# An adaLN block on eight cores: less filler ahead of modulation, the weights' splits dealt out anew, and the attention gate's columns fetched and formed ahead of the others

### Which function is being tuned?

```python
def block(x, c, ...):                      # x: 4 x 1024 x 256, per core one 1024 x 256
    mod = (silu(c) @ wmod).reshape(4, 6, 1, 256)
    sa, ca, ga, sb, cb, gb = (mod[:, i] for i in range(6))
    ga = (2 * (ga >= 0) - 1) * maximum(abs(ga), 0.25)
    gb = (2 * (gb >= 0) - 1) * maximum(abs(gb), 0.25)
    h = layernorm(x) * (1 + ca) + sa
    q, k = rope(silu(h @ Wq)), rope(silu(h @ Wk)); v = h @ Wv        # 16 heads of 16
    out = (tril(q @ k.T)) @ v                                        # linear attention, no softmax
    out = out * sigmoid(h @ Wg1 @ Wg2)
    x = x + ga * ((layernorm(out) * ln_w + ln_b) @ Wo)
    h = layernorm(x) * (1 + cb) + sb
    a = gelu(h @ input_patterns.T).mean(tokens)                      # 2048; keep the top 256
    p = gelu(top(a) @ process_input_weights.T)                       # 1024; keep the top 128
    o = gelu(softmax(top(p)) @ process_values @ output_input_weights.T)   # 2048; keep the top 256
    return x + gb * (top(o) @ output_patterns)                       # one row for all tokens
```

### Which lines change?

The order of the work at the beginning is altered, in four places. Fillers: 12 ahead of the first transposes, 5 behind them and 6 behind the modulation become 8, none and 6. Key weights: their two halves are rounded on ScalarE and VectorE where ScalarE rounded both; VectorE's rounding of the query weights comes behind its copies of the modulation. Value weights: rounded by ScalarE behind the first SiLU, their low part formed on GpSimd; the first tile's value products come behind its rotated transposes, where they were ahead of them. Modulation: the attention gate's 256 columns have a transfer of their own and are formed alone in step 3 as four quarters of 64 columns in four partition groups, spread by one matmul; the other three rows are fetched last, multiplied at the end of step 3, and copied and turned in step 4, and their gate is formed after the last attention step. Declarations of semaphores and the shifted columns of the constants are left out of the diff.

```diff
--- before.py
+++ after.py
...
-CONST = P + 4
-IDLE_FIRST = 12
-IDLE_SECOND = 5
-IDLE_THIRD = 6
+CONST = P + 8
+IDLE_FIRST = 8
+IDLE_SECOND = 6
...
@@ -539,14 +538,15 @@
             for i, w in enumerate((wq, wk)):
                 sp.dma_start(w_raw[:, :, i * E:(i + 1) * E], w.rearrange("(k p) n -> p k n", p=P)).then_inc(wqk_in[i], 16)
             sp.dma_start(x_all[:, 1:2, :], x_rows[:, 1:2, :]).then_inc(x_in[0], 16)
+            sp.dma_start(first_sb[:, CONST:FIRST], first_c[:, CONST:FIRST]).then_inc(trig_in, 16)
             sp.dma_start(w_raw[:, :, 2 * E:WCOLS], wvg.rearrange("(k p) n -> p k n", p=P)).then_inc(wvg_in, 16)
-            sp.dma_start(first_sb[:, CONST:FIRST], first_c[:, CONST:FIRST]).then_inc(trig_in, 16)
+            sp.dma_start(x_all[:, 2:4, :], x_rows[:, 2:4, :]).then_inc(x_in[1], 16)
+            sp.dma_start(wmod_sb[:, :, FREE:FREE + E], wmod_rows[:, :, FREE:FREE + E]).then_inc(wmod_gate_in, 16)
             sp.dma_start(wg2_raw[:], wg2).then_inc(wg2_in, 16)
-            sp.dma_start(wmod_sb[:, :, FREE:6 * E], wmod_rows[:, :, FREE:6 * E]).then_inc(wmod_rest_in, 16)
-            sp.dma_start(x_all[:, 2:4, :], x_rows[:, 2:4, :]).then_inc(x_in[1], 16)
             sp.dma_start(later_sb[:], later_c).then_inc(sel_in, 16)
             sp.dma_start(wo_raw[:], wo.rearrange("(k p) n -> p k n", p=P)).then_inc(wo_in, 16)
             sp.dma_start(x_all[:, 4:NT, :], x_rows[:, 4:NT, :]).then_inc(x_in[2], 16)
+            sp.dma_start(wmod_sb[:, :, FREE + E:6 * E], wmod_rows[:, :, FREE + E:6 * E]).then_inc(wmod_rest_in, 16)
...
             sp.wait_ge(out_ps, NT)
+            sp.wait_ge(gates_ready, 3)
...
@@ -625,6 +626,9 @@
                     pool.tensor_tensor(h_lo[:, t % 2], hT[:, t % 2], h_hi[:, t % 2].bitcast(F32), ALU.subtract).then_inc(h_lo_ready, 1)
                     if t == 0:
                         x_power(1)
+                        pool.wait_ge(wk0_wv_hi_ready, 2)
+                        pool.tensor_tensor(w_lo[:, :, QK:WCOLS], w_raw[:, :, QK:WCOLS], w_hi[:, :, QK:WCOLS].bitcast(F32),
+                                           ALU.subtract).then_inc(wv_lo_ready, 1)
...
@@ -715,9 +719,7 @@
                     last.then_inc(hT_ready, 1)
                     if t == 0:
                         act.wait_ge(wqk_in[1], 16)
-                        act.activation(w_hi[:, :, E:QK], w_raw[:, :, E:QK], ACT.Copy).then_inc(wk_hi_ready, 1)
-                        act.wait_ge(wvg_in, 16)
-                        act.activation(w_hi[:, :, QK:WCOLS], w_raw[:, :, QK:WCOLS], ACT.Copy).then_inc(wv_hi_ready, 1)
+                        act.activation(w_hi[:, 0, E:QK], w_raw[:, 0, E:QK], ACT.Copy).then_inc(wk0_wv_hi_ready, 1)
...
@@ -782,6 +784,9 @@
                 if t is not None:
                     act.wait_ge(qk_ps, t + 1)
                     act.activation(ps_qk[:, :], ps_qk[:, :], ACT.Silu).then_inc(silu_ready, 1)
+                    if t == 0:
+                        act.wait_ge(wvg_in, 16)
+                        act.activation(w_hi[:, :, QK:WCOLS], w_raw[:, :, QK:WCOLS], ACT.Copy).then_inc(wk0_wv_hi_ready, 1)
...
 
             pe.wait_ge(idle_set, 1)
             run_idle(IDLE_FIRST)
-            def rest_of_modulation():
-
-                pe.wait_ge(wmod_rest_in, 16)
+            def gate_of_attention():
+
+
+                pe.wait_ge(wmod_gate_in, 16)
                 pe.wait_ge(mod_zeroed, 1)
                 for k in range(KT):
                     for c in range(4):
-                        at = FREE + c * E
-                        last = mm(ps_f[0][32 * c:32 * c + B, 0:E], silu_c[:, k, :], wmod_sb[:, k, at:at + E],
+                        at = FREE + c * CH
+                        last = mm(ps_f[0][32 * c:32 * c + B, 0:CH], silu_c[:, k, :], wmod_sb[:, k, at:at + CH],
                                   k == 0, k == KT - 1)
                 last.then_inc(mod_ps, 1)
 
-            def spread_gates():
+            def spread_gate():
 
 
                 pe.wait_ge(sel_in, 16)
-                pe.wait_ge(gates_ready, 1)
+                pe.wait_ge(gates_ready, 2)
+                mm(ps_f[1][:, E:2 * E], selrows, gate_step[:]).then_inc(gates_ps, 1)
+
+            def rest_of_modulation():
+
+                pe.wait_ge(wmod_rest_in, 16)
+                pe.wait_ge(mod_zeroed, 2)
+                for k in range(KT):
+                    for c in range(1, 4):
+                        at = FREE + c * E
+                        last = mm(ps_f[1][32 * c:32 * c + B, 0:E], silu_c[:, k, :], wmod_sb[:, k, at:at + E],
+                                  k == 0, k == KT - 1)
+                last.then_inc(mod_ps, 1)
+
+            def turn_modulation():
+
+                pe.wait_ge(mod_rows_ready, 2)
+                pe.wait_ge(wo_ga_ready, 1)
                 for k in range(KT):
                     last = pe.transpose(ps_f[1][:, k * P:(k + 1) * P], mod_rows[:, k * P:(k + 1) * P], ident)
                 last.then_inc(modT_ps, 1)
-                mm(ps_f[1][:, E:2 * E], selrows[0:B, :], gate_rows[0:B, :]).then_inc(gates_ps, 1)
 
             def fold_norm():
 
@@ -977,6 +999,18 @@
                                   t == 0 and chunk == 0 and k == 0, True)
                 last.then_inc(state_ps[chunk], 1)
 
+            def values(t):
+
+                if t == 0:
+                    pe.wait_ge(wk0_wv_hi_ready, 2)
+                    pe.wait_ge(wv_lo_ready, 1)
+                pe.wait_ge(h_lo_ready, t + 1)
+                wait(pe, v_ready, t)
+                wait(pe, tg_ready, t)
+                for i, (h, w, k) in enumerate(terms):
+                    last = mm(ps_v[:, 0:E + HD], h[:, t % 2, k, :], w[:, k, QK:WCOLS], i == 0, i == len(terms) - 1)
+                last.then_inc(v_ps, 1)
+
             def qk_terms(t, first_term, end):
                 for i in range(first_term, end):
                     h, w, k = terms[i]
@@ -986,20 +1020,19 @@
             pe.wait_ge(const_in, 16)
             pe.wait_ge(xh_ready, 1)
             turn(xh[:, 0, :], KT).then_inc(xT_ps, 1)
-            run_idle(IDLE_SECOND)
-            pe.wait_ge(silu_c_ready, 1)
+            pe.wait_ge(silu_c_ready, 2)
             for k in range(KT):
                 pe.wait_ge(wmod_in[k], 16)
                 for c in range(4):
                     last = mm(ps_s[1][:, c:c + 1], wmod_sb[:, k, c * P:(c + 1) * P], silu_c[:, k, :], k == 0 and c == 0, k == KT - 1)
             last.then_inc(mod_ps, 1)
-            run_idle(IDLE_THIRD)
+            run_idle(IDLE_SECOND)
 
             terms = [(h, w, k) for h, w in ((h_hi, w_hi), (h_lo, w_hi), (h_hi, w_lo)) for k in range(KT)]
             for step in range(STEPS):
 
                 if step == 4:
-                    spread_gates()
+                    spread_gate()
 
 
                 t = tiles(step, 2)
@@ -1011,16 +1044,8 @@
 
 
                 t = tiles(step, 3)
-                if t is not None:
-                    if t == 0:
-                        pe.wait_ge(wv_hi_ready, 1)
-                        pe.wait_ge(w_ready, 3)
-                    pe.wait_ge(h_lo_ready, t + 1)
-                    wait(pe, v_ready, t)
-                    wait(pe, tg_ready, done(step - 1, 3))
-                    for i, (h, w, k) in enumerate(terms):
-                        last = mm(ps_v[:, 0:E + HD], h[:, t % 2, k, :], w[:, k, QK:WCOLS], i == 0, i == len(terms) - 1)
-                    last.then_inc(v_ps, 1)
+                if t:
+                    values(t)
 
 
                 t = tiles(step, 4)
@@ -1042,13 +1067,15 @@
                     wait(pe, qkT_ready, t)
                     wait(pe, hT_ready, done(step, 2))
                     turn(qk_rot[:, t % 3, :], 2 * KT).then_inc(qkT_ps, 1)
+                    if t == 0:
+                        values(t)
 
 
                 t = tiles(step, 2)
                 if t is not None:
                     if t == 0:
-                        pe.wait_ge(wq_hi_ready, 1)
-                        pe.wait_ge(wk_hi_ready, 1)
+                        pe.wait_ge(wk0_wv_hi_ready, 1)
+                        pe.wait_ge(wq_wk1_hi_ready, 2)
                     pe.wait_ge(h_hi_ready, t + 1)
                     wait(pe, rot_ready, t)
                     qk_terms(t, 0, 2)
@@ -1073,6 +1100,7 @@
 
 
                 if step == 4:
+                    turn_modulation()
                     fold_norm()
 
 
@@ -1080,7 +1108,7 @@
 
 
                 if step == 3:
-                    rest_of_modulation()
+                    gate_of_attention()
 
 
                 t = tiles(step, 2)
@@ -1124,6 +1152,10 @@
                     if t == 0:
                         pe.wait_ge(wg2_steps, 4)
                     mm(ps_v[:, 0:E], g_T[:], wg2_x[:]).then_inc(gate_ps, 1)
+
+
+                if step == 3:
+                    rest_of_modulation()
 
 
                 ffn(step, 3)
@@ -1235,6 +1267,7 @@
             for k in range(2):
                 last = pe.transpose(ps_t[:, k * P:(k + 1) * P], part[:, k * P:(k + 1) * P], ident)
             last.then_inc(pa_ps, 1)
```

(82 more changed lines are left out.)

### What did one profiled run look like?

The page is one execution under the profiler, slowest core; times in us unless marked ns, Lnnn a source line. Parts: engine busy times, 40 slices in busy tenths (PEclk is TensorE's granted clock), DMA queues, the critical chain, the costliest instruction groups (busy, mean ns, idle before and its releaser), DMA issues.

```text
span 174.5 us, 4564 instructions; the slowest of 8 cores (172.7 to 174.5 us)
## 1 busy us (share of the span) xinstructions
PE 163.3 (94%) x1726; PEld 117.9 (68%) x1726; DVE 108.2 (62%) x365; ACT 88.9 (51%) x253; POOL 41.7 (24%) x76
## 2 busy tenths in 40 slices
PE   6986999989999999999999999999989998999990
PEld 2544488868898989787888888888835434344560
DVE  4159797989899998984251507400267656647632
ACT  3047545867977979695736565445521003702100
POOL 5032101816372827434216410000000000000000
PEclk9999699999999999999999999999999999999999
DMA  5999943030403030221000000000599902894004
GB/s 124 227 301 324 375 123 120 6 120 4 120 4 120 4 124 14 112 73 51 0 0 0 0 4 2 0 0 0 133 257 352 336 14 76 283 337 150 6 4 120
DMA packets 10886, 19.29 MB, mean 111 GB/s; under 512 B 1216, under 2 KB 7920, under 8 KB 10480
## 3 DMA queue, kind: packets, MB, share of 16 engines
q1 hardware_dynamic: 10576, 18.92, 34.8%
q10 hardware_dynamic: 288, 0.07, 0.2%
HBM read 18.47 MB, written 0.52 MB: 109 GB/s over the span
## 4 chain that ended last, share of the span: by engine, by line
PE 73%; DMA 11%; DVE 9%; issue 2%; ACT 2%; POOL 1%; DVEq 0%; SPq 0%; ACTq 0%
PE ps_f L857 30%; DMA wp_over<-wp_t 11%; PE ps_o L857 10%; PE ps_s L857 8%; PE ps_v L857 7%; PE ps_qk L857 7%; PE ps_t L932 4%; PE ps_t L857 3%; PE ps_f L932 2%; DVE high L1651 2%; PE ps_v L1109 1%; DVE qk_rot L1418 1%; DVE rope_s L1561 1%; DVE ps_qk L1581 1%; DVE low_ge L1639 1%
## 5 line engine op out<-in xcount | busy, mean ns | idle before, releaser
L691 ACT ACTIVATE ps_f<-ps_f 128x512 f32<-128x512 f32 x31 | 18.1, 583 | 20.8 <-PE ps_f L857 20.8
L857 PE MATMUL ps_f<-h_hi,pat_hi 128*128 128x512 f32 x62 | 24.6, 397 | 0.0
L857 PE MATMUL ps_f<-h_hi,pat_lo 128*128 128x512 f32 x62 | 24.2, 391 | 0.0
L857 PE MATMUL ps_f<-h_lo,pat_hi 128*128 128x512 f32 x62 | 24.2, 390 | 0.0
L857 PE MATMUL ps_t<-filler,ones_b 128*128 128x512 bf16 (+1 forms) x66 | 17.9, 358 | 0.0
L596 POOL TENSOR_TENSOR rstd<-var_eps,nhalf 128x1 f32<-128x1 f32 x16 | 8.8, 551 | 26.8 <-DVE var_eps L1301 26.8
L857 PEld LDWEIGHTS ps_f<-h_hi,pat_lo 128*128 128x128 f32 x62 | 11.6, 188 | 2.5
L857 PEld LDWEIGHTS ps_f<-h_hi,pat_hi 128*128 128x128 f32 x62 | 11.6, 188 | 2.4
L857 PEld LDWEIGHTS ps_f<-h_lo,pat_hi 128*128 128x128 f32 x62 | 11.7, 188 | 2.2
L1376 DVE TENSOR_TENSOR blocks<-ps_s,later_sb 128x512 f32<-128x512 f32 x16 | 10.2, 681 | 0.5 <-PE ps_s L857 0.5
L713 ACT ACTIVATE hT<-ps_t,modT 128x128 f32<-128x128 f32 x16 | 6.5, 457 | 7.9 <-DVE modT L1347 6.6
(11 more groups left out here) (254 smaller groups left out, 389.9 us busy)
## 6 DMA issues: line engine op xcount, KB each, us to landing
wp_own<-wp_t SPq DMA_DIRECT2D x7, 512.0 KB, 3.9
wp_over<-wp_t SPq DMA_DIRECT2D x1, 2560.0 KB, 12.9
pat_raw<-pat_t SPq DMA_DIRECT2D x1, 2048.0 KB, 9.9
wp_over<-wp_t SPq DMA_DIRECT2D x1, 2048.0 KB, 19.2
outpat_sb<-outpat SPq DMA_DIRECT2D x1, 2048.0 KB, 16.6
wmod_sb<-wmod SPq DMA_DIRECT2D x1, 1024.0 KB, 9.7
wout_sb<-wout_t SPq DMA_DIRECT2D x1, 1024.0 KB, 10.0
wmod_sb<-wmod SPq DMA_DIRECT2D x2, 256.0 KB, 4.1
```

The costliest lines, as they stand in the source:

```text
L691: act.activation(group_bank(n)[:, :], group_bank(n)[:, :], ACT.Gelu, accum_out=acc[:, b, j, half:half + 1]).then_inc(gelu_done, 1)
L857: return pe.matmul(out_ap, lhsT, rhs, start=start, stop=stop, skip_group_check=True)
```

### How fast was the old version?

| | us |
|---|---|
| measured, median of 3 runs (lowest to highest) | 176.7 (175.81 to 177.99) |
| the profiled execution: its own time | 176.31 |
| its span on the slowest core (all cores 172.7 to 174.5) | 174.5 |
| TensorE busy | 163.3 (94%) |
| VectorE busy | 108.2 (62%) |
| ScalarE busy | 88.9 (51%) |
| GpSimd busy | 41.7 (24%) |

### What happened to the run time?

New time over old: 1.0127, so slower.

The changed kernel took 178.68 us (median of 4 runs, 178.47 to 178.94) against 177.34 us of the kernel before beside it. The ratio is 1.0127 with a 95% interval of 1.0078 to 1.0175: slower by 1.3%, about 2.2 us. The ratios in this document are estimated from the executions in the faster of the chip's two states alone, so they are not the quotients of the medians, which take in all executions. The prediction had 176.0 us.

What follows compares the result with a forecast made beforehand. The first 20 us hang on the first tile; later TensorE is nearly full. A 1.4 us earlier first rotated tile, mostly spent again, leaves about 0.7 us of 176.7: 176.0 us predicted, range 174.4 to 177.6.

Steps and rivals of the forecast that it cites:

- Modulation was to end 1.5 to 1.9 us earlier with fewer fillers: Start of the kernel: eight fillers instead of seventeen let modulation, which ended at 9.66 us, end 1.5 to 1.9 us earlier.
- the prediction's own way to the other side: Fewer fillers start modulation and first projections at half clock, and step 4's added work adds to that: 177.6 us.
- The first SiLU was to start 1.3 us earlier: First tile: SiLU, before at 13.33 us, gains 1.3 us, limited by VectorE's key-weight work and key weights landing about 9.1 us.
- The value weights' low part was to go to GpSimd and take 0.72 us off VectorE: Between first SiLU and rotation: moving this 0.72 us of VectorE work brings 0.15 us more, first rotated tile 1.4 us earlier.
- The evictions were to come 1.4 us later and the second SiLU still 0.6 us earlier: ScalarE evicts first-tile values before keys and queries, whose evictions end about 1.4 us later; second SiLU gains only about 0.6 us.
- the rest's return: Three quarters of the modulation's rest, 1.81 us before, return behind the gate's matmul, at clock 1.0 instead of 0.67.
- Step 4 was to take on a copy and two transposes, and what is left at 30 us to reach the end: One 0.42 us copy and two transposes move onto step 4; the gain left at 30 us, about 0.7 us, reaches the end.

### Why was the prediction wrong?

**The measured outcome and its main cause.** The kernel became slower by 1.27% (ratio 1.0127, 1.0078 to 1.0175), where a gain of about 0.7 us was forecast. By the point estimates more than half of the loss is one part of the change: the first tile's value products, moved behind the transposes of its rotated queries and keys, together with the value weights' late rounding. Put alone into the kernel before, that part gave 177.55 us against 176.00, a ratio of 1.0071 (1.0032 to 1.0110). With the value weights and values alone put back as before, the changed kernel starts the third tile's rotated transposes at 35.61 us in the mean of eight cores, instead of 37.37 (35.56 in the kernel before).

It acts twice. First by order: TensorE makes the values only after a wait for VectorE's rotation, and ScalarE evicts them (1.5 us, 20.16 to 21.61 us on core 0) ahead of the keys and queries, which the head products need, and ahead of the next SiLU. Below is core 6, which had full clock (2.4 GHz) from 15 to 25 us in both kernels, first before, then after:

```profile
14.30 0.49 PE L857 MATMUL ps_v<-w_hi,h_hi 128*128 128x272 f32 x2 [0.24 <-issue]
...
15.67 1.11 ACT L735 ACTIVATE v_bd<-ps_v 64x128 f32<-64x128 f32 x4
16.50 0.66 PE L932 MATMUL ps_t<-first_sb,qk_rot 128*128 128x128 f32 x4 [1.21 <-DVE qk_rot L1418]
...
17.20 0.84 ACT L762 ACTIVATE keo<-ps_t,first_sb 128x256 f32<-128x256 f32 x2 [0.41 <-PE ps_t L932]
...
19.75 0.58 ACT L784 ACTIVATE ps_qk<-ps_qk 128x512 f32<-128x512 f32 x1 [0.71 <-PE ps_qk L857]
```

```profile
15.51 0.66 PE L954 MATMUL ps_t<-first_sb,qk_rot 128*128 128x128 f32 x4 [1.81 <-DVE qk_rot L1463]
15.92 0.50 PE L862 MATMUL ps_v<-w_hi,h_hi 128*128 128x272 f32 x2
...
17.30 1.11 ACT L737 ACTIVATE v_bd<-ps_v 64x128 f32<-64x128 f32 x4
...
18.44 0.84 ACT L764 ACTIVATE keo<-ps_t,first_sb 128x256 f32<-128x256 f32 x2
...
20.14 0.63 ACT L786 ACTIVATE ps_qk<-ps_qk 128x512 f32<-128x512 f32 x1
```

From the rotated transposes to the keys' eviction passed 0.70 us before and 2.93 us after, to the second SiLU 3.25 and 4.63 us. That SiLU waited for TensorE before (0.71 us); now ScalarE's own queue holds it back, as on seven of the eight cores. The distance between the rotated transposes of tile 0 and tile 1 grows on this core from 9.21 us to 10.47 us.

Second by clock: before, the values filled part of the pause ahead of the rotated transposes. Now TensorE idles there for 2.43 us instead of 1.21 us on core 0, and on most cores what follows runs at half clock (1.2 GHz). The stretch of 15 to 20 us (the third number from the end is the granted clock), core 6 before and cores 6 and 2 after:

```profile
15.00:20.00 5.00, 3.79 (x37) 2.06 (x35) 4.80 (x15) 3.51 (x12) 1.87 (x4) 1.00 1.01 335
```

```profile
15.00:20.00 5.00, 3.71 (x41) 2.66 (x41) 4.76 (x17) 2.98 (x11) 2.14 (x5) 1.00 0.44 144
```

```profile
15.00:20.00 5.00, 4.12 (x30) 3.23 (x31) 3.69 (x15) 1.85 (x8) 1.80 (x5) 0.66 0.48 165
```

Core 6 kept 1.00 and took 10.47 us from tile 0 to tile 1; core 2 was granted 0.66 and took 11.53 us: by this pair the clock costs 1.06 us more. Seven of eight cores took 11.43 us or more after the change. Before it two cores, 0 and 4, had a clock of 0.67 and 0.68 there, with 10.47 and 10.48 us; the six at full clock took 9.21 us (three of them) to 10.07 us. Over all kernels that were profiled, with the values behind the transposes 23 of 24 cores had a granted clock of 0.50 to 0.76 in these 5 us; with the values ahead of them it was 9 of 32, and 7 of 8 in the kernel with fillers and values both put back, whose rotation came late for another reason (3.93 us from first SiLU to rotated transposes). No run moved the values and kept the clock, so how the loss divides between order and clock rests on these comparisons of cores. The Trainium skill (TensorE: Matmul & The Clock Gate, Part 1) says that the throttled clock is the default and activity releases it; by that rule a pause with its work taken out puts the clock at risk, and these rows agree.

**Modulation was to end 1.5 to 1.9 us earlier with fewer fillers: half right, and it did not carry on.** The copies of the modulation started 1.1 us earlier in the mean of eight cores (8.63 against 9.71 us), but on core 0 later (10.05 against 9.70). There the transposes had to wait for the identity's transfer until 6.1 us, which the fillers had hidden, and on cores 0, 4 and 5 the sixteen products took 3.41 us instead of 1.84. On core 4 no wait stood between the fillers and the transposes, so the wait is not what kept the clock low. This was the prediction's own way to the other side (half clock for modulation and first projections), set at 177.6 us, the upper end of its range.

**The first SiLU was to start 1.3 us earlier: failed.** It gained 0.06 us in the mean (13.27 against 13.33 us), from 12.23 us on the best core to 14.72 us on core 0, where it had been 12.56 to 13.80. The first pair of projections took 1.1 to 1.4 us instead of 0.7. From the copies of the modulation to this SiLU passed 4.64 us in the mean instead of 3.62. It was 4.53 us when only fillers were taken out of the kernel before, and 3.67 us when they were put back into the changed one: the half clock behind fewer fillers ate the gain, and the key weights' new order has almost no part in that. Against the forecast this step misses by 1.24 us in the mean and by 2.69 us on core 0, the slowest. A mean gain would not have counted either: the slowest core sets the time, and a wider spread makes that one later. Yet the fillers are not the main cause of the loss, for they took away a gain rather than adding a cost: eight instead of seventeen ahead of modulation, alone in the kernel before, gave 1.0028 (0.9990 to 1.0066), and putting them back into the changed kernel left it at 1.0108 (1.0078 to 1.0138).

**The value weights' low part was to go to GpSimd and take 0.72 us off VectorE: right, size off.** First SiLU to first rotated transposes went from 2.97 to 2.92 us, 0.05 us where 0.15 was forecast. GpSimd's subtraction took 1.34 us and ended at 17.28 us on core 0, ahead of the values at 18.41: not on the path.

**The evictions were to come 1.4 us later and the second SiLU still 0.6 us earlier: failed.** That is 0.8 us more from the rotated transposes to the second SiLU. On core 0, from which it was read, the distance grew by 0.92 us (4.79 to 5.71), close to that; in the mean of eight cores it grew by 1.97 us (3.64 to 5.61), on core 6 at full clock by 1.38. So this step misses by 1.17 us in the mean. The mechanism, the values evicted first, was named. What failed is that its room was read from core 0. There, and on core 4, the second SiLU had waited 2.15 and 2.20 us for TensorE, because the modulation's rest ran at low clock (1.89 us) ahead of the second tile's products; later evictions could use that wait up for nothing. On the other six cores the rest had taken 1.04 us and the wait was 0.70 to 0.73 us. The same holds for the rest's return "in a clock of 1.0 instead of 0.67": its twelve products did take 1.04 us on every core, but six cores had no low clock there to win back. And nothing in the change removed the cause of the low clock; it took TensorE's work out of the very pause ahead of it, and the low clock spread to seven cores. The second SiLU came 2.26 us later on core 0 (23.35 against 21.09 us) and 1.85 us later in the mean.

**Step 4 was to take on a copy and two transposes, and what is left at 30 us to reach the end: right.** From tile 1's rotated transposes to tile 2's passes about 0.22 us more on every core, and from there to the end core 0 takes 138.2 us in both kernels. The modulation's new placement with the new order of transfers, alone, gave 0.9995 (0.9954 to 1.0035).

**What stays open.** The three single effects measured, 0.71% for the values, 0.28% for the fillers and nothing for the modulation (0.9995), make about 0.9% of 1.27%. Their intervals allow no more to be said of what remains, or of whether the effects add up. The key weights' new order was never run alone. With fillers and values as before it made the kernel 1.0187 (1.0089 to 1.0284), against 0.9995 without it, because the second tile's statistics then stood ahead of the first tile's rotation; in the change itself the distance from first SiLU to rotated transposes is as short as before (2.92 us). An eviction of keys ahead of values, or fillers in the pause, was not tried.

### What carries over to other kernels?

Work that looks movable because its engine waits anyway may be, as the values here, what keeps that engine's clock up on most cores: before taking it out of a pause, look at the granted clock behind the pause on all cores, not on the slowest alone. When a product moves behind another, the engine that evicts both now serves them in the new order: follow the chain through that queue to the next product. And where the metric is the slowest core, a gain at the start must be read as the latest core's, not as the mean; and a wait that seems to leave room on one core, as the 2.15 us here, is to be checked on the others.

### What did the runs show of the hardware?

The share of granted clock read 1.00 for the first 15 us of core 0 while the fillers took 0.45 us each and the modulation 3.41 us (0.24 and 1.84 us in the kernel before). At the beginning of a kernel the duration of a known matmul tells the clock, the clock's column does not.

Cores of one run, with one program, differ in it: after the change cores 0, 4 and 5 made the modulation's sixteen products in 3.41 us, cores 3 and 7 in 2.00 and 1.84 us. The Trainium skill (TensorE: Matmul & The Clock Gate, Part 1) calls the number of cold matmuls variable from run to run; here it varies from core to core as well.

VectorE's subtraction of 128x512 from SBUF took 1.04 us where it began with 0.49 us of GpSimd's subtraction still to run, and 0.68 to 0.69 us with GpSimd idle. (With only 0.15 us still to run, as in the kernel before at 11.80 us, it took 0.70.) The reverse was seen too. Below, first core 0 of the changed kernel, then core 0 of the kernel before, where the subtraction began first and GpSimd's power of one column took 0.95 us (0.56 us in the changed kernel):

```profile
11.61 0.73 POOL L626 TENSOR_TENSOR h_lo<-hT,h_hi 128x256 fp32r<-128x256 f32 x1 [6.61 <-DVE h_hi L1471]
11.85 1.04 DVE L1386 TENSOR_TENSOR w_lo<-w_raw,w_hi 128x512 fp32r<-128x512 f32 x1
```

```profile
11.80 0.70 DVE L1351 TENSOR_TENSOR w_lo<-w_raw,w_hi 128x512 fp32r<-128x512 f32 x1
11.96 0.95 POOL L603 TENSOR_TENSOR x_rstd<-x_var_eps,nhalf 128x1 f32<-128x1 f32 x1
```

The Trainium skill (SBUF — State Buffer, SBUF: two separate sides) says that GpSimd and a VectorE instruction with two inputs in SBUF lock a shared pair of ports, and that whichever starts first keeps it for its whole instruction. These four rows agree in who is held up; VectorE's 0.35 us of delay is less than the 0.49 us left on GpSimd's row, whose end is a rough figure. Work given to GpSimd is therefore not wholly free for VectorE.
